# First norm and feed-forward of a state-space layer: a new order of every engine's work, and the first loads placed in the last channel tile

**Trace summary.** The page is one execution under the profiler, slowest core; times in us unless marked ns, Lnnn a source line. Parts: engine busy times, 40 slices in busy tenths (PEclk is TensorE's granted clock), DMA queues, the critical chain, the costliest instruction groups (busy, mean ns, idle before and its releaser), DMA issues.

```text
span 2450.3 us, 48019 instructions; the slowest of 8 cores (2430.9 to 2450.3 us)
## 1 busy us (share of the span) xinstructions
PE 1584.3 (65%) x16180; PEld 1189.4 (49%) x16304; DVE 1928.0 (79%) x1439; ACT 1605.2 (66%) x1603; POOL 1434.9 (59%) x733
## 2 busy tenths in 40 slices
PE   4724666666666666665666666662444499999991
PEld 1214565565555655565655556562322255555540
DVE  1279999999999999999999999995755355555533
ACT  2356888888888888887888888862745344444410
POOL 0016899899899899889889889841222012222211
PEclk9955767767777777767777776875577799999995
DMA  9947999999999999999999999967553356666489
GB/s 316 317 112 143 181 175 178 175 175 180 176 178 178 177 173 181 172 179 179 177 179 176 178 175 178 170 131 244 206 203 141 111 190 222 221 215 211 162 247 338
DMA packets 962951, 466.58 MB, mean 190 GB/s; under 512 B 918036, under 2 KB 926356, under 8 KB 950040
## 3 DMA queue, kind: packets, MB, share of 16 engines
q1 hardware_dynamic: 957240, 383.82, 74.3%
q10 hardware_dynamic: 5472, 79.69, 9.2%
HBM read 205.42 MB, written 39.85 MB: 100 GB/s over the span
## 4 chain that ended last, share of the span: by engine, by line
PE 31%; DVE 25%; issue 17%; DMA 12%; ACT 7%; SPq 4%; POOL 3%; another core or an unknown queue 1%; DVEq 1%; ACTq 0%; POOLq 0%
DVE hr L1057 19%; PE ps_F L663 15%; PE ps_I L552 7%; DMA xld<-xT 4%; PE ps_y L586 3%; PE ps_y L577 2%; PE ps_T L646 2%; SPq L342 2%; ACT dAr L783 2%; ACT Er L774 2%; SPq L348 2%; DVE damax L1099 1%; DMA ych<-yT_st 1%; DMA hT<-hr 1%; ACT qb L846 1%
## 5 line engine op out<-in xcount | busy, mean ns | idle before, releaser
L1057 DVE TENSOR_TENSOR_SCAN hr<-dAr,carry,ps_I 128x1024 bf16<-128x1024 bf16 x384 | 871.3, 2321 | 5.0 <-PE ps_I L552 4.9
L1279 POOL TENSOR_TENSOR wr<-Er,up 128x1024 bf16<-128x1024 bf16 x367 | 776.5, 2127 | 153.3 <-ACT Er L774 149.8
L783 ACT ACTIVATE dAr<-dto,A_sb 128x1024 bf16<-128x1024 f32 x512 | 585.8, 1145 | 195.5 <-DVE hr L1057 189.6
L552 PE MATMUL ps_I<-diagB,uT 128*128 128x128 bf16 x4096 | 421.2, 264 | 403.4 <-DVE hr L1057 387.0
L552 PEld LDWEIGHTS ps_I<-diagB,uT 128*128 128x128 bf16 x4096 | 339.3, 121 | 466.1 <-issue 462.8
L663 PE MATMUL ps_F<-slab,xqT 128*128 128x512 bf16 x1989 | 458.2, 386 | 5.2 <-issue 1.8
L774 ACT ACTIVATE Er<-dtp,A_sb 128x1024 bf16<-128x1024 f32 x384 | 436.7, 1138 | 15.7 <-DVE wr L1013 9.1
L1290 POOL TENSOR_TENSOR gz<-hr,Crep 128x1024 bf16<-128x1024 bf16 x128 | 272.2, 2126 | 86.6 <-DVE hr L1057 86.6
L586 PE MATMUL ps_y<-hT,diagC 128*128 128x128 bf16 x3072 | 298.6, 259 | 34.0 <-DMA hT<-hr 33.4
L1057 DVE TENSOR_TENSOR_SCAN hr<-dAr,carryZ,ps_I 128x1024 bf16<-128x1024 bf16 x128 | 300.1, 2344 | 25.5 <-PE ps_I L552 18.9
L663 PEld LDWEIGHTS ps_F<-slab,xqT 128*128 128x128 bf16 x2048 | 202.2, 100 | 239.7 <-issue 19.2
(11 more groups left out here) (93 smaller groups left out, 1946.4 us busy)
## 6 DMA issues: line engine op xcount, KB each, us to landing
Wn<-W ACTq DMA_DIRECT2D x30, 2048.0 KB, 9.4
xld<-xT SPq DMA_DIRECT2D x32, 1024.0 KB, 11.0
xp<-xT SPq DMA_DIRECT2D x32, 512.0 KB, 5.1
xo<-xT SPq DMA_DIRECT2D x32, 512.0 KB, 5.0
slab<-x_own SPq DMA_DIRECT2D x8, 2048.0 KB, 9.2
dch<-x_own SPq DMA_DIRECT2D x64, 256.0 KB, 2.9
r_st<-dch SPq DMA_DIRECT2D x56, 256.0 KB, 4.0
yT_st<-yTs SPq DMA_DIRECT2D x32, 256.0 KB, 3.0
```

Source lines behind the costliest of these rows:

```text
L552: mm = pe.matmul(ps[:, c * 128 : (c + 1) * 128], uT[i % 2][:, c * 128 : (c + 1) * 128], diagB[:, o : o + 128], start=True, stop=True)
L783: act.activation(dAr[g % 4][:], dto[i % 3][:], AF.Exp, scale=A_sb[:, g : g + 1]).then_inc(a_dA, 1)
L1057: nc.vector.tensor_tensor_scan(hr[g % 5][:], dAr[g % 4][:], ps_I[place[("O", g)] % 2][:], first, OP.mult, OP.add).then_inc(v_O, 1)
L1279: g_.tensor_tensor(wr[k % 4][:], Er[k % 3][:], up[i % 2][:], OP.mult).then_inc(g_w, 1)
```

**Starting point.**

| | before |
|---|---|
| PE / DVE / ACT / POOL busy, share of the span | 65% / 79% / 66% / 59% |
| end of the last scan (us from the start of the span) | 1668.1 |
| first row tile's addition starts | 1704.82 |
| first matmul of `ffn(0, 0)` | 1768.51 |
| maximum of x3 / x7 starts | 1779.2 / 1868.3 |
| first matmuls of slab 1's loop | 1962.9 |
| addition (DVE, L1092), mean of one | 4.42 |
| eviction of 8 transposes by DVE (L1123) / by ACT (L855) | 0.69 / 1.02 |
| feed-forward output, its two DVE operations (L1143, L1157) | 0.75 and 0.75 |
| load of one x tile, 2 MB (L391), median from issue to landing | 9.2 |

**Computes.**

```python
def _L0_attn_ref(x, A_log, D, x_proj_w, dt_proj_w, dt_proj_b):   # x: (4, 2048, 4096)
    A = -jnp.exp(A_log)                                          # (4096, 16)
    xp = jnp.einsum('bld,rd->blr', x, x_proj_w)
    dt_in, B, C = xp[..., :128], xp[..., 128:144], xp[..., 144:]
    dt = jax.nn.softplus(jnp.einsum('blr,dr->bld', dt_in, dt_proj_w) + dt_proj_b)
    # h = exp(dt*A)*h + dt*B*x ; y_t = sum_n h*C, scanned over time
    ...
    return y + D * x

def _L0_ffn_ref(a, weight):                                      # weight: (4096, 4096)
    w_scale = max(|weight|, axis=-1) / 127
    w_q = round(weight / w_scale)                                # int8
    a_scale = max(|a|, axis=-1) / 127
    x_q = round(a / a_scale)                                     # int8
    return (x_q @ w_q.T * a_scale * w_scale.T).astype(float16)

x = _layernorm(x + _L0_attn_ref(x, ...))
x = _layernorm(x + _L0_ffn_ref(x, L0_ffn_weight))
```

**Change tried.** Hunk by hunk:

- The buffers of the scan part are declared in another order, and so are those of the feed-forward part (`qb`, `Wn` and slab 1, which holds xe, now come first): Wn and slab 1 come to lie on buffers of the scan part that the last channel tile no longer uses. The hunk that reorders the scan part's declarations is left out below.
- SyncE issues the loads of W0, W1 and x0 (6 MB) at slot 498 of 512, 14 slots before the last, after waits for the last use of the buffers below them. They were issued after the last y was stored. The loads of the later tiles follow in a new order.
- `ffn` can be issued in two halves of 16 matmuls; in slab 0 two groups of transposes go in front of each half.
- On VectorE the addition of the next row tile, or the maximum of a later W block, stands between the two evictions of a tile; on ScalarE the square sum of the next tile stands between its two.
- GpSimd centres one tile more before the first residual.

```diff
@@ -178,11 +180,12 @@
 
 
         esF = ExitStack()
+        qb = [sb(esF, f"qb{k}", D, F16) for k in range(2)]
+        Wn = [sb(esF, f"Wn{k}", D) for k in range(2)]
+        slab1 = sb(esF, "slab1", NT * 512, BF16)
         xqT = sb(esF, "xqT", NT * L, BF16)
-        slab = [sb(esF, f"slab{k}", NT * 512, BF16) for k in range(2)]
-        Wn = [sb(esF, f"Wn{k}", D) for k in range(2)]
+        slab = [sb(esF, "slab0", NT * 512, BF16), slab1]
         ye = sb(esF, "ye", D, BF16)
-        qb = [sb(esF, f"qb{k}", D, F16) for k in range(2)]
         o16 = [sb(esF, f"o16{k}", 512, F16) for k in range(2)]
         dch = [sb(esF, f"dch{k}", 512) for k in range(4)]
         ych = [sb(esF, f"ych{k}", 512, BF16) for k in range(4)]
@@ -380,6 +383,16 @@
                     load_xp(i + 3)
                 if n == 9 and i + 2 < NT:
                     load_xo(i + 2)
+                if g == G - 14:
+
+                    sp.wait_ge(a_ln, 2 * NT)
+                    sp.wait_ge(a_E, G)
+                    sp.wait_ge(p_c, nx(G))
+                    sp.wait_ge(p_P, nz(G))
+                    sp.wait_ge(v_P, nz(G))
+                    for b in range(2):
+                        sp.dma_start(out=Wn[b][:], in_=W_in[b * 128 : (b + 1) * 128, :]).then_inc(l_W[b], 16)
+                    sp.dma_start(out=xe[0], in_=x_own[0:128, :]).then_inc(l_xe[0], 16)
             store_y(NT - 1)
 
 
@@ -431,27 +444,24 @@
                 sp.dma_start(out=r_hbm[tt * 128 : (tt + 1) * 128, jg * 512 : (jg + 1) * 512],
                              in_=dch[q % 4][:]).then_inc(l_rst[q % 4], 16)
 
-            for b in range(2):
-                sp.dma_start(out=Wn[b][:], in_=W_in[b * 128 : (b + 1) * 128, :]).then_inc(l_W[b], 16)
-            load_x(0)
+            load_x(1)
             sp.wait_ge(l_yst[0], 16 * (NT // 2))
             sp.wait_ge(l_yst[1], 16 * (NT // 2))
             load_y(0)
-            for tt in range(1, 4):
+            load_y(1)
+            for tt in range(2, 5):
                 load_x(tt)
                 load_y(tt)
             for q in range(4):
                 load_xy(q)
-            load_x(4)
-            load_y(4)
-            for tt in range(5, NC8):
+            for tt in range(5, 7):
                 load_x(tt)
                 load_y(tt)
-                if tt >= 6:
-                    load_xy(tt - 2)
-                store_r(tt - 5)
-            for q in range(3, NC8 * NJ):
-                if 6 <= q + 3 < NC8 * NJ:
+            store_r(0)
+            load_x(7)
+            load_y(7)
+            for q in range(1, NC8 * NJ):
+                if q + 3 < NC8 * NJ:
                     load_xy(q + 3)
                 if q < NC8 * (NJ - 1):
                     store_r(q)
@@ -647,7 +657,7 @@
                                    is_transpose=True, start=True, stop=True)
                 mm.then_inc(p_T, 1)
 
-            def ffn(jg, tt):
+            def ffn(jg, tt, half=None):
                 q = jg * NC8 + tt
                 if jg == 0:
 
@@ -659,10 +669,12 @@
                     pe.wait_ge(a_ev, 24 + 8 * jg)
                 if q >= 5:
                     pe.wait_ge(v_fo, q - 4)
-                for kt in range(NT):
+                kts = range(NT) if half is None else range(half * NT // 2, (half + 1) * NT // 2)
+                for kt in kts:
                     mm = pe.matmul(ps_F[q % 5][:], xqT[:, kt * L + tt * 128 : kt * L + (tt + 1) * 128],
                                    slab[jg % 2][:, kt * 512 : (kt + 1) * 512], start=(kt == 0), stop=(kt == NT - 1))
-                mm.then_inc(p_F, 1)
+                if half != 0:
+                    mm.then_inc(p_F, 1)
 
             def spread_scale(jg):
 
@@ -690,13 +702,22 @@
             turn_x(1)
             turn_W(3)
             spread_scale(0)
-            for tt in range(5):
-                ffn(0, tt)
-                turn_x(tt + 2)
-            turn_x(7)
-            for tt in range(5, 8):
-                turn_W(tt - 1)
-                ffn(0, tt)
+            turn_x(2)
+
+            for tt in range(3, 8):
+                transpose_q(tt, 0)
+                transpose_q(tt, 1)
+                ffn(0, tt - 3, 0)
+                transpose_q(tt, 2)
+                transpose_q(tt, 3)
+                ffn(0, tt - 3, 1)
+            for b in range(4, 7):
+                transpose_W(b, 0)
+                transpose_W(b, 1)
+                ffn(0, b + 1, 0)
+                transpose_W(b, 2)
+                transpose_W(b, 3)
+                ffn(0, b + 1, 1)
             turn_W(7)
             spread_scale(1)
             for jg in range(1, NJ):
@@ -891,49 +912,50 @@
                 act.dma_start(out=out_hbm[tt * 128 : (tt + 1) * 128, :], in_=rl[tt % 4]).then_inc(l_out[tt % 4], 16)
 
             act.wait_ge(g_eps, 1)
-            def norm_x(tt):
-                row_scale(tt)
-                quant_x(tt)
-
-            def take_x(tt):
-                evac_q(tt, 1)
-                evac_q(tt, 3)
-
-            def take_W(b):
-                evac_W(b, 1)
-                evac_W(b, 3)
-
             quant_W(0)
             quant_W(1)
-            take_W(0)
-            norm_x(0)
-            take_W(1)
+            evac_W(0, 1)
+            row_scale(0)
+            evac_W(0, 3)
+            quant_x(0)
+            evac_W(1, 1)
+            evac_W(1, 3)
             quant_W(2)
-            take_x(0)
-            norm_x(1)
-            take_W(2)
+            evac_q(0, 1)
+            row_scale(1)
+            evac_q(0, 3)
+            quant_x(1)
+            evac_W(2, 1)
+            evac_W(2, 3)
             quant_W(3)
-            take_x(1)
-            norm_x(2)
-            take_W(3)
+            evac_q(1, 1)
+            row_scale(2)
+            evac_q(1, 3)
+            quant_x(2)
+            evac_W(3, 1)
+            row_scale(3)
+            evac_W(3, 3)
             scale_rows(0)
-            norm_x(3)
-            take_x(2)
-            for tt in range(4, 8):
-                norm_x(tt)
-                if tt < 6:
+            for tt in range(3, 8):
+                quant_x(tt)
+                if tt in (4, 5):
                     load_W(tt)
-                take_x(tt - 1)
-                square_r(tt - 4)
+                evac_q(tt - 1, 1)
+                if tt < 7:
+                    row_scale(tt + 1)
+                evac_q(tt - 1, 3)
+                if tt >= 4:
+                    square_r(tt - 4)
             quant_W(4)
-            take_x(7)
+            evac_q(7, 1)
+            evac_q(7, 3)
             square_r(4)
-            for b in range(5, 8):
+            for b in range(5, 9):
                 quant_W(b)
-                take_W(b - 1)
-                square_r(b)
-            quant_W(8)
-            take_W(7)
+                evac_W(b - 1, 1)
+                evac_W(b - 1, 3)
+                if b < 8:
+                    square_r(b)
             scale_rows(1)
             for jg in range(1, NJ):
                 for tt in range(NC8):
@@ -1175,53 +1197,55 @@
                 v.tensor_scalar(rl[tt % 4], rl[tt % 4], fst[:, f : f + 1], fst[:, f + 5 : f + 6],
                                 OP.subtract, OP.mult).then_inc(v_n, 1)
 
-            def take_x(tt):
-                evac_q(tt, 0)
-                evac_q(tt, 2)
-
-            def take_W(b):
-                evac_W(b, 0)
-                evac_W(b, 2)
-
             absmax_W(0)
             absmax_W(1)
+            evac_W(0, 0)
             add_y(0)
-            take_W(0)
+            evac_W(0, 2)
             absmax_d(0)
-            take_W(1)
+            evac_W(1, 0)
+            evac_W(1, 2)
             absmax_W(2)
+            evac_q(0, 0)
             add_y(1)
-            take_x(0)
+            evac_q(0, 2)
             act_scale(0)
             absmax_d(1)
-            take_W(2)
+            evac_W(2, 0)
+            evac_W(2, 2)
             absmax_W(3)
+            evac_q(1, 0)
             add_y(2)
-            take_x(1)
+            evac_q(1, 2)
             act_scale(1)
             absmax_d(2)
-            take_W(3)
+            evac_W(3, 0)
             add_y(3)
-            take_x(2)
-            act_scale(2)
-            absmax_d(3)
-            for tt in range(4, 8):
-                ffn_out(tt - 4)
-                if tt == 7:
+            evac_W(3, 2)
+            for tt in range(3, 8):
+                absmax_d(tt)
+                evac_q(tt - 1, 0)
+                if tt < 7:
+                    add_y(tt + 1)
+                else:
+                    absmax_W(5)
+                evac_q(tt - 1, 2)
+                act_scale(tt - 1)
+                if tt >= 4:
+                    ffn_out(tt - 4)
+                if tt == 6:
                     absmax_W(4)
-                add_y(tt)
-                take_x(tt - 1)
-                act_scale(tt - 1)
-                absmax_d(tt)
+            evac_q(7, 0)
+            evac_q(7, 2)
+            act_scale(7)
             ffn_out(4)
-            absmax_W(5)
-            take_x(7)
-            act_scale(7)
```

(36 more changed lines are left out.)

**Forecast.** The order of work, not any engine, was taken to bound the stage between the last channel scan and the steady feed-forward; gains of 10 + 7 + 30 + 36 = 83 us, less 7, gave about 76: 2377 us, range 2353 to 2403.

**After the run.** Change in run time: -1.5%.

The changed kernel took 2418.71 us, the median of 3 runs (2415.65 to 2424.91), against 2453.25 before: a ratio of 0.9851, 95% interval 0.9804 to 0.9899. It is faster, by 34.5 us and not by 76, and lies outside the range. The profiled execution took 2415.65 us.

The account below looks back on a forecast made before the run.

Parts of the forecast that it names:

- head: early loads: Last scans to first addition: scans slip about 8 us, y0 follows 2 MB instead of 6; net gain about 10.
- lead-in to x3: Stretch before the row-tile loop: the added overlap is worth about 7 us.
- loop x3 to x7: Row-tile loop: VectorE's work makes 13 to 14 us a tile instead of 22.3; four periods save about 30.
- W stretch to slab 1: Four W tiles after the row tiles: about 12 us each, set by PE; 94.5 becomes about 58, saving 36.
- reserve for transfers: Whole stage: 7 us taken off the gain, since its bytes move in two thirds of the time.
- a ring through the reload of x's two buffers: Row-tile loop: addition, centring, maximum, quantization and a 9.2 us reload over two tiles give 13 to 14 us a tile.

**Why the prediction was wrong.**

**The direction and the main cause.** The prediction held that the order of work, and no engine, bounded the stage between the scans and the steady feed-forward, and that the new order would make the kernel faster. That was right, and it is the main cause of the gain: with the three early loads put back in their old place and the new order and the new places of the buffers kept, the kernel took 2421.5 us, a ratio of 0.987 to the kernel before, against 0.985 for the whole change. Its stages from the first addition to slab 1 kept their new lengths within 1 us. The gain lies where one tile's step stood behind another's: in the mean of eight cores the way from the first addition to the maximum of x3, the fourth of the eight row tiles x0 to x7, fell from 74.3 to 67.6 us, from there to that of x7 from 88.8 to 71.7, from there to slab 1, where the regular loop starts, from 94.5 to 81.8. These 36.5 us, with 1.9 in the unchanged slabs, less 6.3 lost between the scans and the first addition (the head), make 32.1 of the 34.2 us between the mean spans; the other 2 lie ahead of the last 16 scans, within what differs from run to run. Forecast were 76, so the step that failed is the size of three of the four terms: the largest miss is the stretch of W blocks, 23 us short, then the head, 16, and the loop over the row tiles x3 to x7, 13.

| term of the sum, us | forecast | measured |
|---|---|---|
| head: early loads | 10 gained | 6.3 lost |
| lead-in to x3 | 7 gained | 6.7 gained |
| loop x3 to x7 | 30 gained | 17.1 gained |
| W stretch to slab 1 | 36 gained | 12.7 gained |
| reserve for transfers | 7 lost | in the terms above |

One output moved from the loop into the W stretch, so the two are best compared as a sum: 66 us forecast, 29.8 measured.

**The head: right mechanism, wrong size, wrong sign of the sum.** The prediction saw that the transposes of the last states would stand behind 6 MB and land some 20 us later, and a transpose did take 20.6 us. It let the scans slip by 8 us, since five state buffers cover the rest of the delay. VectorE stopped for 13.4 us in the mean, on every core (12.9 to 14.3). VectorE did not stop for a buffer: it waited 13.6 us on the slowest core for ps_I, the input of the next scan, and TensorE, which fills it, was itself waiting 13.2 us for the transposed state, earlier in its list. The slack is what TensorE's order leaves, not the number of buffers. It is not a matter of the queue either: with the same loads issued by ScalarE the stop was 14.5 us, and for 18 of the 23.7 us that a transpose took the two queues advanced packet for packet (364 and 378), 250 bytes against 15 KB each. It is the burst: cut into twelve pieces of 512 KB, one behind each slot, the same 6 MB left a longest transpose of 7.5 to 10.2 us by core, and the scans lost 2.9 us. The second half of the miss is y0, the first row tile's share of the scans' result, for which the first addition waits. The prediction had it follow 2 MB instead of 6. But x1 was issued ahead of it, and W2 and W3 went out from ScalarE's queue at 1691.4 and 1695.9, since W0 and W1 were now quantized sooner; y0 took 19.5 us at 331 GB/s, against 28.3 before. What was taken from the front of the queue was filled up again.

**The W stretch: a ring through ScalarE was not followed.** The forecast was 12 us a tile, set by TensorE's own work. It was 13.6 us, and no engine was full (TensorE, the busiest, was busy for 58.5 of the 83 us from 1849 to 1932). A ring of steps, each of which releases the next until the first comes round again, set it: output 1.6, square sum 0.8, quantization 3.6, eviction 1.0, transposes 1.0, half a feed-forward tile 4.7, with 0.9 between them, one after another, because ScalarE's list had the square sum of the last output ahead of the next quantization, and that ahead of the eviction TensorE waited for. With the quantization put ahead of the square sum the stretch fell from 81.8 to 66.1 us and the kernel to 2409.5 us, a ratio of 0.979. The other part is the count: 58 us at 12 a tile is less than five tiles, and 81.8 at 13.6 is six. Behind the maximum of x7 at 1851.5 came five outputs, at 1866.9 to 1921.3 us, and slab 1 at 1932.7; the prediction counted four tiles, as in the kernel before.

**The loop over x3 to x7: a sum of busy times taken for a period, and terms left out.** The forecast was 13 to 14 us a tile, VectorE's own operations, with a ring through the reload of x's two buffers of the same length. Measured are 71.7 / 4 = 17.9, and (71.7 - 4.9) / 4 = 16.7 without the maximum of W4, which falls into this loop and was missing in the sum. The rest is not one cause. Three chains of about 16 us lie beside one another here: VectorE's own list, with a scale product of 0.15 us that took 3.0 to 3.3 in each of the four tiles on the slowest core because GpSimd's centring ran; TensorE's half tiles behind ScalarE's evictions; and the transfers. In the changed kernel the first holds most: VectorE sat idle for 6 of the 72.3 us. With the product put ahead of the addition the loop took 70.5 us, with ScalarE's first eviction put ahead of its quantization as well 71.9, with the second put ahead of the square sum too 70.1, where unchanged loops differ by 0.8 from run to run. The first edit removed its own hold, the last the wait for TensorE, the second nothing, and each time the next chain was there. What stands in the last of these traces is the wait for y, 11.5 us from issue to landing with the DMA engines at a share of 0.98 and 352 GB/s, and 4.5 us of addition. The prediction had taken the median of 9.2 us for a load of x from a kernel that spread its transfers over 22 us a tile, and gave y no time at all, though y has a single buffer and so its load and the addition follow one another in every tile. But VectorE's list is next at once: in the period of 16.0 us it waited for y for 1.31, and 2.2 of its busy time was again the hold by the centring, now on an output operation (2.98 us instead of 0.75). No run took bytes away, gave y a second buffer or moved the centring, so it stays open which of the chains would have to go for 13 to 14 us.

**What the reserve should have been.** The prediction named the pressure on the transfers and took 7 us for it. In the changed kernel the last gap before an addition in this loop, 1822.0 to 1835.6 us, ran at 352 GB/s with a share of 0.96. An estimate from the bytes per period (2 MB of x, 1 of y, 2 of W in two of the four, 0.4 of residual inputs) and the rates that these traces show at a full share, 325 to 352 GB/s, gives 10 to 17 us a tile before any engine is counted.

**What to carry to other kernels.**

When a list is reordered, the new period is not the sum of the busiest engine; follow each result once around, through every engine's list, until it releases its own successor, and take the longest such ring, the transfers among them. Bytes moved into a gap of a DMA-light stage should go in pieces no longer than the slack of what shares the engines with them: here a free share of one half said nothing of the 20.6 us behind a burst, another queue did not help (23.7 us), and twelve pieces did. When several rings have nearly the same length, cutting one moves little, as in the loop here: count how many are within a microsecond or two before promising a gain.

**What the runs showed of the hardware.**

Two small VectorE operations with two SBUF inputs did not run beside GpSimd's centring but ended with it or just behind it. In the changed kernel the centring and the product of one number a row:

```profile
1790.79 3.68 POOL L1335 TENSOR_SCALAR slab<-slab,nmean 128x4096 f32<-128x4096 f32 x1 [11.73 <-DVE nmean L1117]
...
1791.18 3.29 DVE L1129 SCALAR_TENSOR_TENSOR asc<-damax,drstd 128x1 f32<-128x1 f32 x1
```

Both end at 1794.47. On all eight cores each of the six products that start while a centring runs, 48 in all, takes 1.58 to 3.30 us and ends within 0.01 us of the centring's end. Without the centring beside it the product takes 0.15 us; evictions from PSUM (0.69) and the output's first operation, which reads PSUM (0.75), were not held; the output's second one, with two SBUF inputs, took 2.98 us with the product out of its way and the centring beside it. The profile counts such a hold as busy time; two ends that coincide give it away. The Trainium skill, "SBUF — State Buffer", section "Who interferes with whom", says that a VectorE instruction with two SBUF inputs contends with a GpSimd instruction that reads SBUF, and that the one that comes second waits for the whole of the first. The trace agrees.

A 256 KB transpose in 256-byte packets, 3.0 us alone, took 20.6 us behind 6 MB in packets of 14.6 KB on its own queue and 23.7 us beside them on the other.
